# A one-core Perceiver kernel: the first self attention's softmax in two column halves, GpSimd's low parts placed by waits, and the second self attention's copies shared by two engines

## The chip, the cores and the metric

The kernel runs on one core of one Trainium2 chip. The metric is the device time of one execution in microseconds (us); lower is better. The core has five engines that run on their own and meet only through semaphores: TensorE (PE in the profile), VectorE (DVE), ScalarE (ACT), GpSimd (POOL) and SyncE (SP, which here only issues DMAs).

## What is computed

Two Perceiver layers on a latent array `x` of 64 tokens by 128 features, with a context of 6272 rows by 128. All in float32:

```
x = x + L0_xattn(_layernorm(x), ctx)     # one head over 6272 context rows
x = x + L0_attn(_layernorm(x))           # 16 heads of width 8, rotary, causal, softmax over 64 keys
x = x + L0_ffn(_layernorm(x))            # token groups sent to expert sets by argmax
x = x + L1_xattn(_layernorm(x), ctx)     # 16 heads over 6272 context rows, relative bias
x = x + L1_attn(_layernorm(x))           # 8 heads of width 128, rotary, causal, softmax over 64 keys
x = x + L1_ffn(_layernorm(x))            # 64 experts, top 8, and a shared one
```

The change touches the two self attentions, `L0_attn` and `L1_attn`:

```
scores = einsum('bhqd,bhkd->bhqk', q, k) * scale, masked causally
ex = exp(scores - max(scores)); attn = ex / (sum(ex) + 1e-08)
out = (attn @ v) @ w_out.T + b_out
```

## The kernel before, in words

Every engine has one program, written out by hand in the order in which it runs; `ready(name)` gives a semaphore, `wait_ge` waits for it and `then_inc` raises it. `chain` is VectorE's own semaphore, and `settle()` waits for it, so that an instruction reads what the one ahead of it wrote. The stages of the six blocks follow each other: each begins with a layer norm of the new `x` (`normalise` or `centre` on VectorE, with the power of minus one half on GpSimd, line 337, and the transpose of `xn` on TensorE, line 414).

Beside this chain of small steps runs side work for the second layer's cross attention, which needs the keys of all 6272 context rows cut into three bf16 parts. The keys are made in 13 units of 512 columns ("k" units, numbered 0 to 12 here), the relative bias in three more (13 to 15), the values in 25 units ("v"). Each engine does its share in slots between the steps of the chain, by calls of `fill(slot)`; the table `SLOTS` says which units stand in which slot. A key unit passes through five steps:

- TensorE's matmuls into one of three PSUM banks (line 458);
- ScalarE's copy of the high part, PSUM to bf16 (line 930);
- VectorE's rest, PSUM minus the high part (line 1060), in a buffer that is shown as `bias_tiles` and has four slots;
- ScalarE's copy of the middle part (line 911, `middle_parts`);
- GpSimd's low part, rest minus middle part (line 345, `low_parts`).

"High 8", "rest 8", "middle 8" and "low 8" below are these steps of key unit 8. VectorE's rest of unit i waits for low i - 4, whose buffer it takes. SyncE saves the parts to DRAM in three pieces (units 0 to 4, 5 to 8, 9 to 12) and loads them back stacked; each save waits for the low part of its last unit, and the next waits for the one before.

**The first self attention.** Its slots are b0 to b6: b0 "v", b1 "vk" (unit 6), b2 "k" (7), b3 "kk" (8, 9), b4 and b5 "h", "tk" (10 in two halves, 11), b6 "kb". After `qkv` and the rotary steps (VectorE, the last is line 1188), TensorE puts the scores of all 16 heads into one PSUM bank, 128 partitions by 512 columns (line 566). VectorE scales and masks them (line 1201), takes the row maxima (1204) and subtracts them (1206). ScalarE takes the exponential (955), TensorE transposes in four pieces of 128 columns (573), ScalarE copies these to SBUF (957), and TensorE multiplies by the values (580). VectorE then divides by the sums (lines 1213 to 1222) and TensorE multiplies by `w_out` (586). In the program of ScalarE the slot b3 stands ahead of the wait for `sb`. GpSimd runs one low part (2) behind the power of the second layer norm, waits for `rope0`, clears two buffers and runs low parts 3 to 9 as soon as their middle parts are there; then comes the third layer norm's power.

**The second self attention.** After the rotary steps of its first four heads on GpSimd (378) and of the last four on VectorE (1369), TensorE transposes heads 0 to 3 into bank 4 and heads 4 to 7 into bank 5 (line 822). ScalarE copies bank 4 (993) and VectorE bank 5 (1371), each 128 by 512; the scores (829) of heads 0 to 3 wait for the first copy, those of 4 to 7 for the second. Then follow VectorE's scaling, maximum and subtraction on 128 by 256 (1374, 1377, 1379) and ScalarE's exponential (995).

## Time and profile before

| | |
|---|---|
| time, median of 3 runs | 198.31 us (197.8 to 198.84) |
| the profiled execution's own time | 198.25 us |
| its span in the trace | 196.5 us |
| PE busy | 183.3 us (93%) |
| DVE busy | 134.1 us (68%) |
| ACT busy | 98.3 us (50%) |
| POOL busy | 26.2 us (13%) |
| granted clock of TensorE | full speed in all 40 slices |

The busy shares are averages over very different stages. PE's 93% contains 81 matmuls on zeros (24.6 us) that only fill gaps. From about 81 to 160 us the second cross attention keeps PE and DVE at work; before and after it small dependent steps follow each other, and there the chain of waits, not a share, tells what an instruction is worth. All times below are counted from the start of the span.

### The profile page before, as it was taken

Reading aid. Unit: us, or ns where it says so; the run is one execution under the profiler, and the core shown is the slowest. Engines: PE = TensorE matmul, PEld = TensorE weight load, DVE = VectorE, ACT = ScalarE, POOL = GpSimd, SP = SyncE. Lnnn points to the kernel's source line nnn. Section 1 sums busy time; section 2 is a strip of 40 time slices with the busy share of each in tenths; the row PEclk is TensorE's granted clock in tenths of the full one; section 3 lists DMA queues with packets and bytes.
Section 4 is the critical chain, followed back from the end, with each engine's and each line's share of the span. In section 5 each row is a group of like instructions: output and inputs, shape, how many; then the busy total and the mean of one; then the engine's idle time right before and its main releaser. Section 6 shows DMA issues by size and latency. Waiting matters only on the chain.

```text
span 196.5 us, 5444 instructions
## 1 busy us (share of the span) xinstructions
PE 183.3 (93%) x2252; PEld 118.6 (60%) x2252; DVE 134.1 (68%) x366; ACT 98.3 (50%) x205; POOL 26.2 (13%) x38
## 2 busy tenths in 40 slices
PE   7999998989989899999999999999998999979993
PEld 2456753334648678457777676866777756434372
DVE  1597457877655578798999989789993113855921
ACT  3245115554553356257575757466668642201940
POOL 2160013657542100000000000000000001201000
PEclk9999999999999999999999999999999999999999
DMA  6999999165986757777998369960000000000000
GB/s 207 418 328 290 339 450 424 52 189 217 202 319 160 264 146 224 201 191 181 408 201 199 96 168 301 422 267 0 3 5 0 3 3 0 0 3 0 0 0 10
DMA packets 15288, 33.84 MB, mean 172 GB/s; under 512 B 2064, under 2 KB 8528, under 8 KB 14481
## 3 DMA queue, kind: packets, MB, share of 16 engines
q1 hardware_dynamic: 15120, 33.37, 53.7%
q8 instruction: 18, 0.29, 0.6%
q10 hardware_dynamic: 144, 0.13, 0.3%
q14 instruction: 6, 0.05, 0.1%
HBM read 28.64 MB, written 4.85 MB: 170 GB/s over the span
## 4 chain that ended last, share of the span: by engine, by line
PE 69%; DVE 15%; issue 7%; ACT 6%; POOL 2%; POOLq 0%; DVEq 0%; ACTq 0%
PE PS L730 12%; PE PS L714 11%; PE PS L685 10%; PE PS L463 5%; PE PS L423 4%; PE PS L458 4%; DVE mx L1324 3%; PE PS L516 3%; PE PS L870 2%; DVE cols L1101 2%; ACT f L984 2%; PE PS L504 1%; ACT ctxN L1009 1%; DVE bias_tiles L1060 1%; PE PS L615 1%
## 5 line engine op out<-in xcount | busy, mean ns | idle before, releaser
L984 ACT ACTIVATE f<-PS 128x512 f32<-128x512 f32 (+1 forms) x104 | 52.3, 576 | 28.6 <-PE PS L714 27.6
L1324 DVE TENSOR_REDUCE mx<-PS 128x1 f32<-128x512 f32 (+1 forms) x104 | 62.5, 653 | 5.5 <-PE PS L685 4.2
L730 PE MATMUL PS<-f,v_ones 128*17 128x128 f32 x784 | 27.5, 274 | 0.1
L423 PE MATMUL PS<-zeros 128*128 128x512 bf16 x81 | 24.6, 414 | 1.1 <-POOL ones_row L349 1.1
L730 PEld LDWEIGHTS PS<-f,v_ones 128*17 128x17 f32 x784 | 20.2, 97 | 5.8 <-issue 3.1
L714 PE MATMUL PS<-q_stacked,k_parts 99*128 99x128 bf16 x196 | 18.9, 219 | 1.0 <-ACT f L984 1.0
L714 PE MATMUL PS<-q_stacked,ctxN 99*128 99x128 bf16 x196 | 19.5, 219 | 0.2 <-ACT f L984 0.2
L685 PE MATMUL PS<-k_parts,q_stacked 96*128 96x512 bf16 (+1 forms) x52 | 18.8, 370 | 0.0
L337 POOL TENSOR_TENSOR rstd<-vareps,first_sb 64x1 f32<-64x1 f32 x6 | 3.3, 545 | 116.5 <-DVE vareps L403 107.3
L685 PE MATMUL PS<-ctxN,q_stacked 96*128 96x512 bf16 (+1 forms) x52 | 18.0, 369 | 0.6 <-DVE mx L1324 0.2
L714 PEld LDWEIGHTS PS<-q_stacked,ctxN 99*128 99x128 bf16 x196 | 13.7, 97 | 6.1 <-issue 2.5
L714 PEld LDWEIGHTS PS<-q_stacked,k_parts 99*128 99x128 bf16 x196 | 13.2, 97 | 6.4 <-issue 2.7
L345 POOL TENSOR_TENSOR k_parts<-bias_tiles,k_parts 128x512 bf16<-128x512 f32 (+1 forms) x13 | 14.0, 1097 | 10.2 <-ACT k_parts L911 10.2
L463 PE MATMUL PS<-weight_sb,ctxT 128*128 128x128 f32 x98 | 14.4, 283 | 0.0
L423 PEld LDWEIGHTS PS<-zeros 128*128 128x128 bf16 x81 | 7.7, 106 | 10.5 <-issue 5.7
L924 ACT ACTIVATE v_ones<-PS 128x256 f32<-128x256 f32 (+1 forms) x25 | 9.3, 378 | 9.4 <-PE PS L463 8.8
L463 PEld LDWEIGHTS PS<-weight_sb,ctxT 128*128 128x128 f32 x98 | 12.6, 191 | 2.0 <-issue 0.4
L458 PE MATMUL PS<-ctxT,wk_turned 128*128 128x512 f32 (+2 forms) x30 | 13.6, 551 | 0.0
L930 ACT ACTIVATE k_parts<-PS 128x512 bf16<-128x512 f32 (+1 forms) x13 | 7.4, 569 | 12.4 <-PE PS L458 12.3
L911 ACT ACTIVATE k_parts<-bias_tiles 128x512 bf16<-128x512 f32 (+1 forms) x13 | 7.7, 599 | 4.6 <-DVE bias_tiles L1060 4.6
L1060 DVE TENSOR_TENSOR bias_tiles<-PS,k_parts 128x512 f32<-128x512 f32 (+1 forms) x13 | 8.1, 651 | 0.0
L1300 DVE COPY f<-PS 128x128 f32<-128x128 f32 x8 | 2.3, 284 | 7.7 <-PE PS L730 7.7
(289 smaller groups left out, 259.9 us busy)
## 6 DMA issues: line engine op xcount, KB each, us to landing
f<-f_dram SPq DMA_DIRECT2D x2, 2048.0 KB, 13.7
ctxT<-ctx_t_dram SPq DMA_DIRECT2D x5, 512.0 KB, 7.0
ctxN<-ctx_n_dram SPq DMA_DIRECT2D x5, 512.0 KB, 7.3
ctxT<-up_dram SPq DMA_DIRECT2D x2, 1024.0 KB, 7.9
scratch<-down_dram SPq DMA_DIRECT2D x2, 1024.0 KB, 9.4
k_rows<-k_parts SPq DMA_DIRECT2D x3, 640.0 KB, 6.2
k_parts<-k_rows SPq DMA_DIRECT2D x12, 144.0 KB
k_rows<-k_parts SPq DMA_DIRECT2D x3, 512.0 KB, 6.0
```

What stands on the lines that cost most here:

```text
L345: gp.tensor_tensor(out=part_dst(i, 2), in0=as_part(rest(i)[0:lanes(i, 2)], i), in1=part_dst(i, 1)[0:lanes(i, 2)], op=ALU.subtract).then_in ...
L423: pe.matmul(PS[:, bank, :], zeros[:, :], zeros[:, :].unsqueeze(1).to_broadcast([128, 4, 128]), start=True, stop=True)
L458: mm = pe.matmul(PS[:, bank, lo:hi], wk1[:, :], CT[:, c + lo:c + hi], start=True, stop=True)
L463: mm = pe.matmul(PS[:, bank, i * 128:i * 128 + 128], CT[:, t * 128:t * 128 + 128], we("wkv1")[:, D:2 * D], start=True, stop=True)
L685: mm = pe.matmul(PS[:, bank, 0:w], Q6[0:KR, hp * 128:hp * 128 + 128], k6[hp % STACKS][0:KR, c:c + w], start=True, stop=n > 0)
L714: mm = pe.matmul(PS[:, bank, i * 128:i * 128 + 128], k6[hp % STACKS][0:KR + ONES, t * 128:t * 128 + 128], Q6[0:KR + ONES, hp * 128:hp * 12 ...
L730: mm = pe.matmul(PS[32 * i:32 * i + 17, 6 + hp % 2, 0:128], VX[:, 4 * g + i, hp, :], Pr[:, k % PROB_SLOTS, i * 128:i * 128 + 128], start=( ...
L911: ac.activation(part_dst(i, 1), as_part(rest(i)[0:lanes(i, 1)], i), ACT.Copy).then_inc(ready("part_mid"), 1)
L924: ac.activation(VX[:, 2 * n:2 * n + w // 128, :, 0:16].rearrange("p t h d -> p (t h) d"), PS[:, bank, 0:w].rearrange("p (t d) -> p t d", d ...
L984: ac.activation(Pr[:, k % PROB_SLOTS, 0:w], PS[:, MAX_BANKS + k % ST_BANKS, 0:w], ACT.Exp).then_inc(ready("probs"), 1)
L1060: ve.tensor_tensor(out=as_part(rest(i)[0:p], i), in0=as_part(PS[0:p, bank, 0:w], i), in1=part_dst(i, 0), op=ALU.subtract).then_inc(ready(" ...
L1324: ve.tensor_reduce(mx1[:, b, n:n + 1], PS[:, k % MAX_BANKS, 0:w], X, ALU.max).then_inc(ready("part_max"), 1)
```

## The change

Three edits. In the first self attention VectorE's three softmax steps run twice, on 256 columns each, and ScalarE takes the exponential of each half when it is ready; the middle part of unit 6 and the high parts of units 8 and 9 stand ahead of, between and behind the two exponentials. TensorE's transposes of columns 0 to 255 wait for the first half and the others for the second. GpSimd's low parts get waits: 2 and 3 behind `xn`, 6 to 8 behind both halves of the scores, 9 behind `oTb` (line 1222's result). In the second self attention heads 6 and 7 are transposed into bank 7, ScalarE copies heads 4 and 5 and VectorE heads 6 and 7. The semaphores `sb`, `s1` become `self_scores`, and `eb`, `e1` become `self_exp`.

```diff
--- before.py
+++ after.py
@@ -361,12 +361,17 @@
                 gp.tensor_copy(near_id[r, 0:NEAR_KEYS], bc("bident")[r, r]).then_inc(ready("near_id"), 1)
             gp.wait_ge(ready("near_id"), 5)
             next(powers)
-            low_parts(2, 3)
+            gp.wait_ge(ready("xn"), 2)
+            low_parts(2, 4)
             gp.wait_ge(ready("rope0"), 1)
             gp.memset(c_in, 0.0).then_inc(ready("c_zeros"), 1)
             gp.memset(c_pg, 0.0).then_inc(ready("c_zeros"), 1)
             early = sum(u in SPLIT_OF for u in range(SLOT_UNITS["b5"][0]))
-            low_parts(3, early)
+            low_parts(4, 6)
+            gp.wait_ge(ready("self_scores"), 2)
+            low_parts(6, 9)
+            gp.wait_ge(ready("oTb"), 1)
+            low_parts(9, early)
             next(powers)
             gp.wait_ge(ready("xn"), 3)
             low_parts(early, len(SPLIT_COLS))
@@ -568,8 +573,9 @@
             pe.matmul(PS[0:T, 1, 0:D], ones_row[:, 0:T], ro("bout"), start=True, stop=False)
             fill("b3")
             keep_clock(4, 7)
-            pe.wait_ge(ready("eb"), 1)
             for c in range(4):
+                if c % 2 == 0:
+                    pe.wait_ge(ready("self_exp"), c // 2 + 1)
                 mm = pe.transpose(PS[:, 3, c * 128:c * 128 + 128], b_s[:, c * 128:c * 128 + 128], ident)
             mm.then_inc(ready("pTb_ps"), 1)
             fill("b4")
@@ -819,12 +825,14 @@
             for n in range(2):
                 pe.wait_ge(ready("rope1" if n else "rope1_first"), 2)
                 for h in range(4 * n, 4 * n + 4):
-                    mm = pe.transpose(PS[:, 4 + n, (h % 4) * 128:(h % 4) * 128 + 128], e_r[:, h * 128:h * 128 + 128], ident)
-                mm.then_inc(ready("qkT1_ps"), 1)
+                    bank = 7 if h >= 6 else 4 + n
+                    mm = pe.transpose(PS[:, bank, (h % 4) * 128:(h % 4) * 128 + 128], e_r[:, h * 128:h * 128 + 128], ident)
+                    if h in (3, 5, 7):
+                        mm.then_inc(ready("qkT1_ps"), 1)
 
             for h in range(H1):
                 if h % 4 == 0:
-                    pe.wait_ge(ready(f"qkT1_{h // 4}"), 1)
+                    pe.wait_ge(ready(f"qkT1_{h // 4}"), h // 4 + 1)
                 a, n = h // 4, h % 4
                 mm = pe.matmul(PS[64 * a:64 * a + 64, 6, n * T:n * T + T], e_qkT[:, h, 0:T], e_qkT[:, h, T:2 * T], start=True, stop=True)
             mm.then_inc(ready("s1_ps"), 1)
@@ -911,9 +919,9 @@
                     ac.activation(part_dst(i, 1), as_part(rest(i)[0:lanes(i, 1)], i), ACT.Copy).then_inc(ready("part_mid"), 1)
                     mids[0] += 1
 
-            def fill(slot):
-
-                for u in SLOT_UNITS[slot]:
+            def fill(slot, of=slice(None)):
+
+                for u in SLOT_UNITS[slot][of]:
                     kind, n = UNITS[u]
                     bank = 4 + u % 3
                     if kind == "v":
@@ -950,9 +958,12 @@
             fill("b0")
             fill("b1")
             fill("b2")
-            fill("b3")
-            ac.wait_ge(ready("sb"), 1)
-            ac.activation(b_s, b_s, ACT.Exp).then_inc(ready("eb"), 1)
+            middle_parts(7)
+            for half in range(2):
+                ac.wait_ge(ready("self_scores"), half + 1)
+                c = slice(half * 256, half * 256 + 256)
+                ac.activation(b_s[:, c], b_s[:, c], ACT.Exp).then_inc(ready("self_exp"), 1)
+                fill("b3", slice(half, half + 1))
             ac.wait_ge(ready("pTb_ps"), 1)
             ac.activation(b_pt, PS[:, 3, :], ACT.Copy).then_inc(ready("pTb"), 1)
             fill("b4")
@@ -991,8 +1002,10 @@
             ac.activation(e_vw, PS[:, 2, :], ACT.Copy).then_inc(ready("vw"), 1)
             ac.wait_ge(ready("qkT1_ps"), 1)
             ac.activation(e_qkT[:, 0:4, :].rearrange("p h c -> p (h c)"), PS[:, 4, :], ACT.Copy).then_inc(ready("qkT1_0"), 1)
-            ac.wait_ge(ready("s1"), 1)
-            ac.activation(e_s, e_s, ACT.Exp).then_inc(ready("e1"), 1)
+            ac.wait_ge(ready("qkT1_ps"), 2)
+            ac.activation(e_qkT[:, 4:6, :].rearrange("p h c -> p (h c)"), PS[:, 5, 0:256], ACT.Copy).then_inc(ready("qkT1_1"), 1)
+            ac.wait_ge(ready("self_scores"), 3)
+            ac.activation(e_s, e_s, ACT.Exp).then_inc(ready("self_exp"), 1)
 
 
             ac.wait_ge(ready("router_ps"), 1)
@@ -1198,12 +1211,15 @@
             s3 = b_s.rearrange("p (h t) -> p h t", h=PAIRS)
             fill("b1")
             ve.wait_ge(ready("sb_ps"), 1)
-            ve.scalar_tensor_tensor(out=s3, in0=PS[:, 2, :].rearrange("p (h t) -> p h t", h=PAIRS), scalar=float(HD) ** -0.5,
-                                    in1=bcast(co("causal0"), PAIRS), op0=ALU.mult, op1=ALU.add).then_inc(chain, one())
-            settle()
-            ve.tensor_reduce(b_mx, s3, X, ALU.max).then_inc(chain, one())
-            settle()
-            ve.tensor_tensor(out=s3, in0=s3, in1=bcast(b_mx, T, inner=True), op=ALU.subtract).then_inc(ready("sb"), 1)
+            for half in range(2):
+                c, h = slice(half * 256, half * 256 + 256), slice(4 * half, 4 * half + 4)
+                ve.scalar_tensor_tensor(out=s3[:, h], in0=PS[:, 2, c].rearrange("p (h t) -> p h t", t=T), scalar=float(HD) ** -0.5,
+                                        in1=bcast(co("causal0"), 4), op0=ALU.mult, op1=ALU.add).then_inc(chain, one())
+                settle()
+                ve.tensor_reduce(b_mx[:, h], s3[:, h], X, ALU.max).then_inc(chain, one())
+                settle()
+                ve.tensor_tensor(out=s3[:, h], in0=s3[:, h], in1=bcast(b_mx[:, h], T, inner=True), op=ALU.subtract)\
+                    .then_inc(ready("self_scores"), 1)
             fill("b2")
             fill("b3")
             ve.wait_ge(ready("ob_ps"), 1)
@@ -1367,8 +1383,8 @@
             ve.wait_ge(ready("rope1_mul"), 6)
             for a, op in ((0, ALU.subtract), (1, ALU.add)):
                 ve.tensor_tensor(out=t1[:, hs, a, :], in0=t1[:, hs, a, :], in1=t2[:, hs, a, :], op=op).then_inc(ready("rope1"), 1)
-            ve.wait_ge(ready("qkT1_ps"), 2)
-            ve.tensor_copy(e_qkT[:, 4:8, :].rearrange("p h c -> p (h c)"), PS[:, 5, :]).then_inc(ready("qkT1_1"), 1)
+            ve.wait_ge(ready("qkT1_ps"), 3)
+            ve.tensor_copy(e_qkT[:, 6:8, :].rearrange("p h c -> p (h c)"), PS[:, 7, 256:512]).then_inc(ready("qkT1_1"), 1)
             ve.wait_ge(ready("s1_ps"), 1)
             s3e = e_s.rearrange("p (h t) -> p h t", t=T)
             ve.scalar_tensor_tensor(out=s3e, in0=PS[:, 6, 0:256].rearrange("p (h t) -> p h t", t=T), scalar=1.0 / 128,
@@ -1376,8 +1392,8 @@
             settle()
             ve.tensor_reduce(e_mx, s3e, X, ALU.max).then_inc(chain, one())
             settle()
-            ve.tensor_tensor(out=s3e, in0=s3e, in1=bcast(e_mx, T, inner=True), op=ALU.subtract).then_inc(ready("s1"), 1)
-            ve.wait_ge(ready("e1"), 1)
+            ve.tensor_tensor(out=s3e, in0=s3e, in1=bcast(e_mx, T, inner=True), op=ALU.subtract).then_inc(ready("self_scores"), 1)
+            ve.wait_ge(ready("self_exp"), 3)
             ve.tensor_reduce(e_sum, s3e, X, ALU.add).then_inc(chain, one())
             settle()
             ve.reciprocal(e_rc, e_sum).then_inc(chain, one())
```

What stands in a row on ScalarE (ACT) from the high parts of unit 7 on to the middle parts 7 and 8, before (line 955 is the exponential, 957 the copy of the transposed probabilities):

```order
L930 ACTIVATE k_parts<-PS 128x512 [waits part_ps] x2
L911 ACTIVATE k_parts<-bias_tiles 128x512 [waits part_rest]
L930 ACTIVATE k_parts<-PS 128x512 [waits part_ps]
L955 ACTIVATE scratch<-scratch 128x512 [waits sb]
L957 ACTIVATE scratch<-PS 128x512 [waits pTb_ps]
L911 ACTIVATE k_parts<-bias_tiles 128x512 [waits part_rest] x2
```

And the same place in the changed kernel, from the high part of unit 7 on (lines 965 and 968 are the exponential and the copy, 938 and 919 the high and the middle parts):

```order
L938 ACTIVATE k_parts<-PS 128x512 [waits part_ps]
L919 ACTIVATE k_parts<-bias_tiles 128x512 [waits part_rest]
L965 ACTIVATE scratch<-scratch 128x256 [waits self_scores]
L938 ACTIVATE k_parts<-PS 128x512 [waits part_ps]
L965 ACTIVATE scratch<-scratch 128x256 [waits self_scores]
L938 ACTIVATE k_parts<-PS 128x512 [waits part_ps]
L968 ACTIVATE scratch<-PS 128x512 [waits pTb_ps]
L919 ACTIVATE k_parts<-bias_tiles 128x512 [waits part_rest] x2
```

Before, high 8, middle 6 and high 9 all stood ahead of the exponential; now middle 6 alone stands ahead of the first half's, high 8 between the halves, and high 9 behind the second, ahead of the copy.

On POOL the difference around the low parts of the first self attention, from the second layer norm's power to the third's (`rstd`), with the old lines marked - and the new ones +:

```order
 L337 TENSOR_TENSOR rstd<-vareps,first_sb 64x1 [waits ln_var,near_id]
+L345 TENSOR_TENSOR k_parts<-bias_tiles,k_parts 128x512 [waits part_mid,xn]
 L345 TENSOR_TENSOR k_parts<-bias_tiles,k_parts 128x512 [waits part_mid]
-L366 MEMSET scratch 128x1024 [waits rope0]
-L367 MEMSET scratch 64x256
-L345 TENSOR_TENSOR k_parts<-bias_tiles,k_parts 128x512 [waits part_mid] x7
+L367 MEMSET scratch 128x1024 [waits rope0]
+L368 MEMSET scratch 64x256
+L345 TENSOR_TENSOR k_parts<-bias_tiles,k_parts 128x512 [waits part_mid] x2
+L345 TENSOR_TENSOR k_parts<-bias_tiles,k_parts 128x512 [waits part_mid,self_scores]
+L345 TENSOR_TENSOR k_parts<-bias_tiles,k_parts 128x512 [waits part_mid] x2
+L345 TENSOR_TENSOR k_parts<-bias_tiles,k_parts 128x512 [waits part_mid,oTb]
```

Two low parts instead of one now stand ahead of the two clears, the first of them behind `xn`; of the seven behind the clears six are left, with waits at low 6 and low 9.

In the second self attention, ScalarE's queue of the changed kernel (1004 and 1006 are the copies of heads 0 to 3 and of 4 and 5, 1008 is the exponential; 1002 copies a product for the values):

```order
L1002 ACTIVATE ctxN<-PS 128x512 [waits vw_ps]
L1004 ACTIVATE ctxN<-PS 128x512 [waits qkT1_ps]
L1006 ACTIVATE ctxN<-PS 128x256 [waits qkT1_ps]
L1008 ACTIVATE ctxN<-ctxN 128x256 [waits self_scores]
L1013 ACTIVATE f<-PS,f 128x64 [waits rstd_both,router_ps]
```

Before, the exponential stood right behind the copy of heads 0 to 3; the copy of 256 columns has come between.

## Rows read from the trace of the kernel before

**Rows 1.** The page: the span, and the chain that ended last, by engine.

```profile
span 196.5 us, 5444 instructions
...
PE 69%; DVE 15%; issue 7%; ACT 6%; POOL 2%; POOLq 0%; DVEq 0%; ACTq 0%
```

**Rows 2.** The chain at the second layer norm (start us, us, what).

```profile
31.93 1.18 DVE xn L407
...
33.15 0.27 PE PS L414
```

**Rows 3.** Line 407 on DVE: duration in ns, min/median/max, first and last start.

```profile
L407 DVE TENSOR_SCALAR xn<-x,meanvar,rstd x4: 337/339/1168, 31.9 to 164.8; 64x128 f32<-64x128 f32 x4
```

**Rows 4.** Timeline there (start, us, engine, line, what, count).

```profile
30.39 1.98 PE L458 MATMUL PS<-ctxT,wk_turned 128*128 128x512 f32 x4
...
31.86 1.15 POOL L345 TENSOR_TENSOR k_parts<-bias_tiles,k_parts 128x512 bf16<-128x512 f32 x1
```

**Rows 5.** Timeline of POOL: low parts 3 to 5, 7 to 9, and the power.

```profile
37.34 3.38 POOL L345 TENSOR_TENSOR k_parts<-bias_tiles,k_parts 128x512 bf16<-128x512 f32 x3
...
44.61 3.38 POOL L345 TENSOR_TENSOR k_parts<-bias_tiles,k_parts 128x512 bf16<-128x512 f32 x3 [1.72 <-ACT k_parts L911]
48.55 0.54 POOL L337 TENSOR_TENSOR rstd<-vareps,first_sb 64x1 f32<-64x1 f32 x1 [0.56 <-DVE vareps L403]
```

**Rows 6.** The chain from the scores to the probabilities' copy.

```profile
40.54 0.60 ACT k_parts L930
...
41.66 0.49 ACT k_parts L930
42.15 0.53 ACT scratch L955
42.72 0.67 PE PS L573 x4
...
43.41 0.60 ACT scratch L957
```

**Rows 7.** Timeline of DVE in the first self attention.

```profile
35.70 0.42 DVE L1188 TENSOR_TENSOR scratch<-scratch 64x256 f32<-64x256 f32 x1
...
39.13 0.69 DVE L1201 SCALAR_TENSOR_TENSOR scratch<-PS,const_sb 128x512 f32<-128x512 f32 x1 [0.57 <-PE PS L566]
...
40.58 0.69 DVE L1206 TENSOR_TENSOR scratch<-scratch 128x512 f32<-128x512 f32 x1
...
45.60 0.22 DVE L1218 TENSOR_SCALAR scratch<-scratch 128x64 f32<-128x64 f32 x1
...
46.44 0.52 DVE L1222 TENSOR_TENSOR scratch<-scratch 128x64 f32<-128x64 f32 x1
```

**Rows 8.** Timeline of the second softmax: first of three DVE steps, the exponential.

```profile
172.65 0.42 DVE L1374 SCALAR_TENSOR_TENSOR ctxN<-PS,const_sb 128x256 f32<-128x256 f32 x1 [0.77 <-PE PS L829]
...
174.02 0.42 ACT L995 ACTIVATE ctxN<-ctxN 128x256 f32<-128x256 f32 x1 [2.86 <-DVE ctxN L1379]
```

**Rows 9.** Timeline of the two copies and the scores behind them.

```profile
170.57 0.60 ACT L993 ACTIVATE ctxN<-PS 128x512 f32<-128x512 f32 x1 [1.28 <-PE PS L822]
171.19 0.69 DVE L1371 COPY ctxN<-PS 128x512 f32<-128x512 f32 x1 [0.75 <-PE PS L822]
...
171.62 0.28 PE L829 MATMUL PS<-ctxN 128*64 128x64 f32 x2
...
171.94 0.27 PE L829 MATMUL PS<-ctxN 128*64 128x64 f32 x1
```

**Rows 10.** Timeline of DVE in the last block, GpSimd idle.

```profile
181.50 0.22 DVE L1401 TENSOR_TENSOR f<-f 128x64 f32<-128x64 f32 x1
```

**Rows 11.** The chain at the third layer norm.

```profile
48.41 0.70 DVE bias_tiles L1060
...
50.56 0.22 PE PS L414
```

**Rows 12.** Waits of SyncE's DMA queue, 20 to 90 us.

```profile
SPq L277 <- DMA k_rows<-k_parts: 14.6, 3, 5.9
```

## The prediction

> **What bounds the kernel now.** I read three views. First the page [rows 1]: the span is 196.5 us, and the chain that ended last runs through four engines; so outside the long cross attention an instruction is worth what it takes on that chain. Then the chain itself in the three stretches that the change touches, and last the timelines of the engines beside it, to see what stood ahead of a late instruction in its own queue. The reader is to see three things. At the second layer norm VectorE's `xn` takes 1.17 us where the same line takes 0.34 elsewhere [rows 2, 3], while GpSimd's low 2 runs beside it [rows 4]. In the first softmax VectorE is ready at 40.58 + 0.69 = 41.27, but ScalarE's exponential is reached in the chain only at 42.15, behind two copies of its own queue [rows 6, 7]. In the second self attention the scores of heads 4 to 7 start at 171.94, right after VectorE's copy of 512 columns ended at 171.19 + 0.69 = 171.88 [rows 9]. All three lie on the chain that ended last or directly feed it.
>
> **Term 1, low 2 behind `xn`.** Low 2 started at 31.86 and ended at 33.01; `xn` started at 31.93 and ended at 33.10 [rows 2, 4]. So `xn` was held until GpSimd let go. Without it: 31.93 + 0.34 = 32.27, which is 0.83 less. TensorE must be free as well: its four matmuls of slot a3 end at 30.39 + 1.98 = 32.37 [rows 4], and the transpose, which stood at 33.15 [rows 2], can start there. Gain 0.78 (between 0.78 and 0.83). The rotary steps, the scores and so on hang on this transpose and all come 0.78 earlier.
>
> The Trainium skill, SBUF — State Buffer, section "Who interferes with whom", says that VectorE and GpSimd share one port pair and that whichever starts first keeps it for its whole instruction. The trace agrees on this row, 1.168 against 0.339 us. The rule speaks against the change too: it lets a moved low part hold another operation of VectorE, and by it the sum would be that of rival (a), 0.82 instead of 1.66.
>
> What the move costs: low 2 now starts after 32.27, say 32.35, and low 3 follows; three low parts take 3.38 us, so one every 1.12, the last 1.15 long [rows 5]. Low 3 ends at 32.35 + 1.12 + 1.15 = 34.62. Line 1188, which reads two SBUF operands, moves from 35.70 to 34.92 [rows 7], 0.3 behind it. So this costs nothing; if low 3 came later by more than that, line 1188 would wait for its end, up to 1.1 us. Low 4 leads the row at 37.34 where low 3 stood, so it ends 1.12 + 0.78 earlier, and with it SyncE's first save of the keys, which unit 4 releases. SyncE then mostly waits for its own DMAs (14.6 us in three waits) [rows 12], so the keys come some 1.9 us earlier while TensorE wants them 1.4 earlier: the transfers stay hidden.
>
> **Term 2, the softmax in halves.** The trace of before has no such half in this stage, but the second self attention does the same three steps on 128 by 256: from line 1374's start at 172.65 to the exponential's start at 174.02 is 1.37 us for three steps and the hand-over, and the exponential takes 0.42 [rows 8]. The scores start 0.78 earlier, at 39.13 - 0.78 = 38.35 [rows 7]. The first half is ready at 39.72, the second at 41.09. That is later than a whole one would be (41.27 - 0.78 = 40.49): the split costs VectorE 0.6 us. ScalarE: middle 6 is done by then, the first exponential takes 39.72 to 40.14, high 8 was reached at 40.54 in the chain and its input comes 0.78 earlier, so it is done by about 40.8; ScalarE is idle when the second half comes. Second exponential 41.09 to 41.51. TensorE started 0.04 behind the exponential before (42.15 + 0.53 = 42.68, then 42.72), and four transposes took 0.67, of which the last is 0.27 long [rows 2, 6]; so one every 0.13, and the two that remain take 0.40: 41.55 to 41.95. ScalarE's copy could start at 41.97. Its queue has high 9 ahead, which goes in at 41.51; from one such copy to the next it took 42.15 - 41.66 = 0.49 [rows 6], so 42.00. Before it was 43.41. Gain 1.41 with term 1, so 0.63 for term 2.
>
> The two ends: if a half step took nearly what the whole one takes (0.69 and a gap of 0.03) [rows 7], the second half would come at 38.35 + 6 x 0.72 = 42.67, 1.58 later, and term 2 would be about -0.95. If half steps cost exactly half, the second would be ready 0.4 earlier, but the copy hardly gains, since TensorE still has the two halves' transposes and four matmuls on zeros ahead; so not over 0.7. I take 0.63, since the rows 8 are the same operations in the same shape.
>
> Behind it: VectorE's rests 7 to 9 end at about 43.0, rest 9 behind high 9, and line 1213 is due at 44.83 - 1.41 = 43.4; no wait. Low 6 starts at 41.15 instead of with middle 6, ends at 42.3, and low 7 waits for middle 7, which follows the copy: 44.61 - 1.41 = 43.2 [rows 5]. So lows 7 and 8 lie against VectorE's division exactly as before. Line 1222 took 0.52 where the same shape takes 0.22 with GpSimd idle [rows 7, 10]; low 8 ended at 44.61 + 1.12 + 1.15 = 46.88, and line 1222 at 46.96. It was held by low 8, not by low 9, so the wait of low 9 for `oTb` gains nothing here; were low 8 gone too, it would be 0.30. I take 0. Low 9 runs 45.65 to 46.8 and the power behind it is due at 48.55 - 1.41 = 47.14 [rows 5]: no delay.
>
> **Term 3, the second self attention's copies.** VectorE copies 256 columns instead of 512: 0.42 instead of 0.69 [rows 8, 9], so it ends at 171.61. ScalarE's second copy goes in 0.49 behind the first, at 171.06, and ends at 171.48. TensorE can start the scores of heads 4 to 7 when those of 0 to 3 are in: the last of these started at 171.62, and they follow each other by about 0.07, so 171.69 against 171.94 [rows 9]. Gain 0.25, the bounds 0 (if ScalarE's second copy waits) and 0.27.
>
> **Sum.** 0.78 + 0.63 + 0.25 = 1.66 us. From the profiled execution's own 198.25 (196.5 of span and 1.75 around it; the median of the runs is 198.31) this gives 196.6. After the first self attention everything up to the cross attention is a chain of such steps, so the 1.41 should arrive there, and that loop is paced by its engines, not by a clock time.
>
> **The rivals.** (a) *GpSimd takes the pair at another place.* Line 1218 at 45.60 started between lows 7 and 8: low 8 starts at 44.61 + 1.12 = 45.73, only 0.13 later [rows 5, 7]. Should the division come 0.15 later against the low parts, line 1218 waits for low 8: it ends at 46.96 instead of 45.82, 1.14 lost, and the 0.30 of line 1222 comes back, since low 9 now waits. Net 0.84: 197.4. For it: the margin is thin. Against: both sides hang on the same copy. Chance 0.10. The Trainium skill's rule in SBUF — State Buffer, "Who interferes with whom", would have it decided by who starts first; the trace agrees, since line 1218 started first and took only 0.22 us.
>
> (b) *The gain doesn't arrive.* Something with a fixed time swallows the 1.41 behind the stage, a key transfer or side work that has to be done anyway. Against: no DMA stands in the chain there, only small steps. For: the chain at the third layer norm already runs from the new `x` through rest 10 (48.41) and side matmuls to the transpose at 50.56 [rows 11], so side work does sit in it. The time would be 198.25 - 0.25 = 198.0. Chance 0.12.
>
> (c) *The halves win nothing*, because a half step or ScalarE's order costs more than I take. The time would be 198.25 - 0.78 - 0.25 = 197.2, and up to 198.2 at the bound above. Chance 0.07.
>
> (d) *Slower.* Low 9 now waits for `oTb`, and the power of the third layer norm is queued behind it on GpSimd; `xn`, the transpose and all of the next block wait for that power. The transpose stands at 50.56 - 1.41 = 49.15, so the power (0.54), `xn` (0.34) and low 9 (1.15) need low 9 to start by 47.1. I compute 45.65. Each us later than 47.1 is a us lost; from 48.8 on the whole change loses, and at 49.8 it is over 0.5% slower, 199.3 or more. That would need middle 9 some 4 us late on ScalarE. Chance 0.05.
>
> **How the numbers follow.** My forecast has 0.66; its own range is 196.1 to 197.0. A measurement of this kernel can tell about 0.5%, 1 us, from no change: the bound of faster is 197.3. Faster: 0.66, half of (a), half of (c), 0.75. Slower: (d), 0.05. Same: the rest, 0.20. The range: down to 196.1, where 0.30 of line 1222 and the upper bounds come in (0.05 + 0.07 + 0.02), up to 197.5, which takes in (a) and half of (c): 0.66 + 0.10 + 0.04, 8 in 10.
>
> **What would show it.** `xn` at the second layer norm at 0.34 us and low 2 behind it; the two exponentials at 0.42 us, the second starting near 41.1; the copy of the probabilities near 42.0; line 1222's successor still at about 0.5 us; the transpose of the third layer norm near 49.15; the first scores of the cross attention 1.4 us earlier than before; in the second self attention VectorE's copy at 0.42 and the scores of heads 4 to 7 without a gap. The prediction is wrong if a rival's place shows: a tensor operation of the division over 1 us long, a wait of ScalarE ahead of the second exponential, or the 1.4 us gone again at the start of the cross attention.

## The result, and the profile after

The changed kernel takes 196.84 us (median of 13 runs, 196.33 to 197.88) against 198.5 (13 runs of the kernel before), ratio 0.9914 with a 95% interval of 0.989 to 0.9938. The forecast was 196.6 us, with a range of 196.1 to 197.5. The profiled execution's span fell from 196.5 to 194.8 us.

The row of the line that makes `xn`, 412 now, with the minimum, median and maximum of one in ns, answers to [rows 3]:

```profile
L412 DVE TENSOR_SCALAR xn<-x,meanvar,rstd x4: 338/339/339, 32.1 to 163.4; 64x128 f32<-64x128 f32 x4
```

GpSimd's timeline from there (start in us, then the time of the group) answers to [rows 4, 5]:

```profile
32.53 2.28 POOL L345 TENSOR_TENSOR k_parts<-bias_tiles,k_parts 128x512 bf16<-128x512 f32 x2 [0.45 <-DVE xn L412]
...
36.69 2.27 POOL L345 TENSOR_TENSOR k_parts<-bias_tiles,k_parts 128x512 bf16<-128x512 f32 x2
41.15 1.16 POOL L345 TENSOR_TENSOR k_parts<-bias_tiles,k_parts 128x512 bf16<-128x512 f32 x1 [2.19 <-DVE scratch L1221]
43.24 2.27 POOL L345 TENSOR_TENSOR k_parts<-bias_tiles,k_parts 128x512 bf16<-128x512 f32 x2 [0.93 <-ACT k_parts L919]
45.67 1.15 POOL L345 TENSOR_TENSOR k_parts<-bias_tiles,k_parts 128x512 bf16<-128x512 f32 x1 [0.16 <-DVE scratch L1238]
47.19 0.54 POOL L337 TENSOR_TENSOR rstd<-vareps,first_sb 64x1 f32<-64x1 f32 x1 [0.36 <-DVE vareps L408]
```

No `xn` is held any longer: minimum and maximum are the same, where one took 1.168 us before. Low 2 waits for `xn`, low 6 for the second half's subtraction (line 1221), low 9 for line 1238. The last row is the power of the third layer norm.

ScalarE's timeline in the first softmax, which answers to [rows 6]:

```profile
39.85 0.42 ACT L965 ACTIVATE scratch<-scratch 128x256 f32<-128x256 f32 x1 [1.28 <-DVE scratch L1221]
40.18 0.58 ACT L938 ACTIVATE k_parts<-PS 128x512 bf16<-128x512 f32 x1
41.10 0.42 ACT L965 ACTIVATE scratch<-scratch 128x256 f32<-128x256 f32 x1 [0.34 <-DVE scratch L1221]
41.42 0.58 ACT L938 ACTIVATE k_parts<-PS 128x512 bf16<-128x512 f32 x1
42.05 0.60 ACT L968 ACTIVATE scratch<-PS 128x512 f32<-128x512 f32 x1
```

Each exponential starts as soon as its half is ready (it waited for VectorE), high 8 stands behind the first and high 9 behind the second, and the copy starts at 42.05 instead of 43.41 [rows 6]. VectorE's steps, which answer to [rows 7]:

```profile
38.48 0.42 DVE L1216 SCALAR_TENSOR_TENSOR scratch<-PS,const_sb 128x256 f32<-128x256 f32 x1 [0.57 <-PE PS L571]
...
39.39 0.43 DVE L1221 TENSOR_TENSOR scratch<-scratch 128x256 f32<-128x256 f32 x1
...
40.64 0.42 DVE L1221 TENSOR_TENSOR scratch<-scratch 128x256 f32<-128x256 f32 x1
...
44.23 0.22 DVE L1234 TENSOR_SCALAR scratch<-scratch 128x64 f32<-128x64 f32 x1
...
45.07 0.52 DVE L1238 TENSOR_TENSOR scratch<-scratch 128x64 f32<-128x64 f32 x1
```

Both halves' subtractions (line 1221) take 0.42 to 0.43 us, as the steps of the second softmax do [rows 8]. The division's last multiplication (line 1238) still takes 0.52 us. In the second self attention, against [rows 9]:

```profile
169.20 0.60 ACT L1004 ACTIVATE ctxN<-PS 128x512 f32<-128x512 f32 x1 [1.28 <-PE PS L829]
169.69 0.38 ACT L1006 ACTIVATE ctxN<-PS 128x256 f32<-128x256 f32 x1
169.82 0.42 DVE L1387 COPY ctxN<-PS 128x256 f32<-128x256 f32 x1 [0.75 <-PE PS L829]
169.85 1.13 PE L837 MATMUL PS<-ctxN 128*64 128x64 f32 x16
...
171.01 0.42 DVE L1390 SCALAR_TENSOR_TENSOR ctxN<-PS,const_sb 128x256 f32<-128x256 f32 x1 [0.77 <-PE PS L837]
```

The 16 matmuls of the scores run without a gap now; VectorE's copy has 256 columns and 0.42 us instead of 0.69.

**How small steps are measured here.** The effects asked for are 0.1 to 0.9 us, and single executions of one kernel differ by about 1 us, part of it at the very start: in the profiles of all these kernels the second layer norm's `xn` starts anywhere from 31.45 to 32.40, though the program is the same up to there. So I compare distances inside the trace. Each is read from one execution; how far it repeats is seen where nothing was changed: from the third to the fourth layer norm's `xn` it takes 16.59 to 16.60 us before, in the changed kernel and in nine of the kernels below. A tenth, with the same program there, took 16.84, so a single distance can also be off by 0.2. The stage that the change touches is the one from the start of `xn` of the second layer norm to that of the third ("the stage" below). Before it goes from 31.93 [rows 2] to 49.13, 17.20 us; in the changed kernel it goes from 32.11 to 47.76, 15.65 us:

```profile
32.11 0.34 DVE L412 TENSOR_SCALAR xn<-x,meanvar,rstd 64x128 f32<-64x128 f32 x1 [0.73 <-POOL rstd L337]
...
47.76 0.34 DVE L412 TENSOR_SCALAR xn<-x,meanvar,rstd 64x128 f32<-64x128 f32 x1
```

1.55 us of gain in the stage and 0.27 in the second self attention (from `xn` of the fifth layer norm, 164.80 before and 163.43 now, to line 1374, now 1390, at 172.65 [rows 8] and 171.01: 7.85 against 7.58) make 1.82; the profiled execution began this stage 0.18 later, which leaves 1.64 of the 1.7 by which the spans differ.

### The profile page after: what moved, and what is told of

It is laid out like the page before. It is cut to its first block, busy times and chain, and to the rows that moved or that the text cites. A ratio compares the mean times of both kernels' runs of the same rounds, so it can differ in the third digit from the quotient of the medians.

```text
span 194.8 us, 5452 instructions
## 1 busy us (share of the span) xinstructions
PE 183.0 (94%) x2252; PEld 118.6 (61%) x2252; DVE 133.4 (68%) x369; ACT 98.9 (51%) x207; POOL 26.3 (14%) x38
## 4 chain that ended last, share of the span: by engine, by line
PE 72%; DVE 13%; issue 7%; ACT 5%; POOL 1%; POOLq 0%; DVEq 0%; ACTq 0%
PE PS L736 12%; PE PS L720 11%; PE PS L691 11%; PE PS L463 5%; PE PS L428 5%; PE PS L468 5%; DVE mx L1340 3%; PE PS L521 3%; PE PS L878 2%; DVE cols L1114 2%; ACT f L995 2%; PE PS L509 1%; ACT ctxN L1022 1%; PE PS L621 1%; PE PS L642 1%
```

## The experiments

| kernel | ratio to before, 95% interval | the stage, us |
|---|---|---|
| before | 1 | 17.20 |
| changed | 0.9914 (0.989 to 0.9938) | 15.65 |
| only low 2, 3 behind `xn` | 0.9959 (0.9935 to 0.9983) | 16.37 |
| only halves and ScalarE's order | 1.0034 (1.0013 to 1.0054) | 18.12 |
| only the shared copies | 0.9968 (0.9947 to 0.9989) | 17.19 |
| changed, whole softmax | 0.9913 (0.9879 to 0.9948) | 15.89 |
| changed, ScalarE's old order | 0.9952 (0.993 to 0.9975) | 16.25 |
| changed, no `self_scores`, `oTb` waits | 0.9926 (0.99 to 0.9952) | 16.19 |
| changed, low 8 behind `oTb` | 0.9898 (0.9874 to 0.9923) | 15.44 |
| changed, low 3 beside the rotary addition | 0.9973 (0.9941 to 1.0006) | 16.52 |
| changed, no zero matmuls in b3 | 0.9932 (0.9907 to 0.9958) | 15.66 |
| changed, a clear ahead of line 1218 | 0.9981 (0.9958 to 1.0005) | 16.48 |
| low 8 version, `xn` transposed first | 0.9902 (0.9881 to 0.9923) | 15.45 |
| the same, low 11 behind `permT` | 0.9889 (0.9857 to 0.9921) | 15.44 |

**Only low 2 and 3 behind `xn`.**

```diff
             next(powers)
-            low_parts(2, 3)
+            gp.wait_ge(ready("xn"), 2)
+            low_parts(2, 4)
...
-            low_parts(3, early)
+            low_parts(4, early)
```

> The kernel before with one edit: GpSimd's low parts 2 and 3 run behind the wait for xn, the rest as before. My theory (term 1): xn of the second layer norm takes 0.34 us instead of 1.17, its transpose stands 0.6 to 0.8 us earlier, and the whole kernel gains 0.78 us, so a ratio near 0.996. Rival: the slack reappears behind the scores, since ScalarE's queue still holds high 8, middle 6 and high 9 ahead of the exponential; then the gain is below 0.3 us.

```profile
31.45 0.34 DVE L408 TENSOR_SCALAR xn<-x,meanvar,rstd 64x128 f32<-64x128 f32 x1 [0.73 <-POOL rstd L337]
```

The stage fell by 0.83 us, the whole hold, and the time by 0.4%; the rival is out. Term 1 stands as a term of its own.

**Only the halves.** The kernel before with the edits of the first softmax on VectorE, ScalarE and TensorE, and nothing on GpSimd (`low_parts(2, 3)` and `low_parts(3, early)` stay).

> The kernel before with the softmax in halves and ScalarE's new order, but GpSimd's low parts and the second self attention's copies as before. My theory: low 5 still runs until about 40.7 and holds the first half's subtraction (two SBUF operands) by 0.3 us, so this gives only about 0.3 us of the 0.7 (ratio near 0.998), and the first subtraction takes about 0.8 us instead of 0.43. Rival: low parts don't hold a subtraction with a broadcast operand; then the subtraction takes 0.43 us and the gain is 0.6 to 0.7 us.

A loss where I expected a gain: 0.92 us in the stage. The first subtraction took not 0.8 but 2.07 us. Timelines of VectorE and of GpSimd in this kernel:

```profile
39.79 2.07 DVE L1212 TENSOR_TENSOR scratch<-scratch 128x256 f32<-128x256 f32 x1
41.79 0.41 DVE L1207 SCALAR_TENSOR_TENSOR scratch<-PS,const_sb 128x256 f32<-128x256 f32 x1
```

```profile
37.09 4.49 POOL L345 TENSOR_TENSOR k_parts<-bias_tiles,k_parts 128x512 bf16<-128x512 f32 x4
```

Four low parts run in a row here, since ScalarE's new order brings middle 6 early and low 6 follows low 5 at once. The subtraction came up at 39.79, in low 5 (39.3 to 40.5), and ended at 41.86, after low 6 (41.58). So the halves by themselves are worse than nothing: they put an operation with two SBUF operands beside GpSimd's low parts. The theory named the right place, but a hold of 0.4 us where 1.65 were measured, because I had low 6 still at 41.7. In the kernel before, the subtraction of 512 columns came up at 40.58, in the last 0.14 us of low 5 (39.57 to 40.72), and took its usual 0.69.

**Only the shared copies.** The edits of the second self attention alone.

> The kernel before with the second self attention's copies shared by two engines and nothing else. My theory (term 3): the scores of heads 4 to 7 start without a gap, the kernel gains 0.25 to 0.28 us (ratio near 0.9987), all of it between the first transposes and the scores of the second self attention. Rival: ScalarE's second copy or the transposes into bank 7 come late and the gap stays; then 0.

The stage is unchanged (17.19), and from the fifth layer norm's `xn` (164.68) to the first softmax step (172.26) it is 7.58 us against 7.85, so 0.27 gained, as in the changed kernel:

```profile
172.26 0.42 DVE L1378 SCALAR_TENSOR_TENSOR ctxN<-PS,const_sb 128x256 f32<-128x256 f32 x1 [0.77 <-PE PS L831]
```

The ratio's interval contains this (0.9986), though its middle is lower.

**Order or split.** Two kernels: the changed one with whole steps of 512 columns in ScalarE's new order, and with halves in ScalarE's old order.

```diff
...
             middle_parts(7)
-            for half in range(2):
-                ac.wait_ge(ready("self_scores"), half + 1)
-                c = slice(half * 256, half * 256 + 256)
-                ac.activation(b_s[:, c], b_s[:, c], ACT.Exp).then_inc(ready("self_exp"), 1)
-                fill("b3", slice(half, half + 1))
+            ac.wait_ge(ready("self_scores"), 2)
+            ac.activation(b_s, b_s, ACT.Exp).then_inc(ready("self_exp"), 2)
+            fill("b3")
...
```

The part that is left out makes VectorE's three steps whole again, as in the kernel before.

> The changed kernel with the first softmax whole again (three VectorE steps and one exponential on 512 columns), but ScalarE's new order: middle 6 ahead of the exponential, high 8 and 9 behind it. Theory A (order): the gain of term 2 comes from taking the two high parts out of the exponential's way, and the halves give nothing; then the scores are ready near 40.6, the exponential ends near 41.3 and the time is within 0.2 us of the changed kernel (ratio to before 0.991 to 0.993). Theory B (split): the overlap of the halves is the gain; then this kernel loses 0.4 us or more against the changed one (ratio 0.994 or more).

```diff
-            middle_parts(7)
+            fill("b3")
             for half in range(2):
                 ac.wait_ge(ready("self_scores"), half + 1)
                 c = slice(half * 256, half * 256 + 256)
                 ac.activation(b_s[:, c], b_s[:, c], ACT.Exp).then_inc(ready("self_exp"), 1)
-                fill("b3", slice(half, half + 1))
```

> The changed kernel with ScalarE's old order: high 8, middle 6 and high 9 all ahead of the two exponentials of 256 columns. Theory A (order): high 9's input comes near 40.7, so the first exponential starts near 41.3 and the second near 41.7; the copy of the probabilities comes 0.4 us later than in the changed kernel and the time is 0.4 us higher (ratio to before near 0.9935). Theory B (split): the halves alone keep the gain; then the time equals the changed kernel's within 0.1 us.

The stage is 15.89 us with whole steps and 16.25 with the old order, against 15.65 with both edits and 16.37 with neither (the kernel with only low 2 and 3 behind `xn`; it lacks the later waits too, but its low 6 started at 40.43, when its subtraction had ended at 39.96). So the order alone gives 0.48, the split alone 0.12, both 0.72: two thirds are the order's, and the split is worth 0.24 once the order is right. With whole steps high 8 and high 9 still stand ahead of the copy, which starts 10.17 us after `xn` instead of 9.94:

```profile
40.47 0.63 ACT L963 ACTIVATE scratch<-scratch 128x512 f32<-128x512 f32 x1 [2.21 <-DVE scratch L1217]
41.01 1.07 ACT L938 ACTIVATE k_parts<-PS 128x512 bf16<-128x512 f32 x2
41.96 0.60 ACT L966 ACTIVATE scratch<-PS 128x512 f32<-128x512 f32 x1
```

With halves in the old order, ScalarE's timeline has the copy 10.53 us after `xn` (32.02), 0.59 later than in the changed kernel, where I had expected 0.4:

```profile
41.30 0.72 ACT L965 ACTIVATE scratch<-scratch 128x256 f32<-128x256 f32 x2
42.55 0.60 ACT L967 ACTIVATE scratch<-PS 128x512 f32<-128x512 f32 x1 [0.53 <-PE PS L579]
```

Theory A was right in the larger part, but the split is not nothing; at the level of whole runs (0.9913 and 0.9914) it can't be seen, in the trace it can.

**The two late waits.**

```diff
-            low_parts(4, 6)
-            gp.wait_ge(ready("self_scores"), 2)
-            low_parts(6, 9)
-            gp.wait_ge(ready("oTb"), 1)
-            low_parts(9, early)
+            low_parts(4, early)
```

> The changed kernel without GpSimd's waits for self_scores and oTb: low parts 4 to 9 run as soon as their middle parts are there. My theory: these two waits give nothing; low 6 runs from about 38.6, lows 7, 8 and 9 in a row from 43.2, line 1222's successor is held by low 8 as before (0.52 us), the time equals the changed kernel's within 0.1 us. Rival: low 6, started earlier, holds a subtraction of the halves (two SBUF operands) at 39.4 until its end near 39.8 and the second half comes up to 0.4 us late; then the time is 0.3 to 0.4 us higher.

My theory fell. The stage is 0.54 us longer. VectorE's timeline:

```profile
38.99 0.97 DVE L1217 TENSOR_TENSOR scratch<-scratch 128x256 f32<-128x256 f32 x1
```

Low 6 now ran from about 38.5 to 39.67 and held the first half's subtraction by 0.55, which passes through to the second half. It is the same event as in the kernel with the halves alone, shortened since low 2 and 3 are out of the way. From the probabilities' copy (42.18) to the third `xn` (47.90) it takes 5.72 us against 5.71 in the changed kernel, and the multiplication 0.53, so it is `self_scores` that carries the 0.54, and `oTb` nothing. Whole runs can't tell this: the ratios are 0.9926 and 0.9914, with intervals that overlap.

**Low 8 behind `oTb`, low 9 behind `xn`.**

```diff
-            low_parts(6, 9)
+            low_parts(6, 8)
             gp.wait_ge(ready("oTb"), 1)
-            low_parts(9, early)
+            low_parts(8, 9)
             next(powers)
             gp.wait_ge(ready("xn"), 3)
-            low_parts(early, len(SPLIT_COLS))
+            low_parts(9, len(SPLIT_COLS))
```

> The changed kernel with low 8 moved behind the wait for oTb and low 9 behind the third layer norm's power and xn. My theory: line 1222's successor, held by low 8 now, falls from 0.52 to 0.22 us, everything behind comes 0.30 us earlier, the time is 0.3 us below the changed kernel's (ratio to before near 0.990). Rival: the power or a rest waits for the later low parts and eats the 0.30; or the multiplication takes 0.52 us for a reason of its own and nothing changes.

```profile
44.67 0.22 DVE L1238 TENSOR_TENSOR scratch<-scratch 128x64 f32<-128x64 f32 x1
45.50 0.28 DVE L1182 TENSOR_TENSOR x<-PS,x 64x128 f32<-64x128 f32 x1 [0.61 <-PE PS L592]
```

The multiplication takes 0.22, so it was low 8 that held it. Of the 0.30, 0.21 arrive in the stage; line 1182 waits 0.61 us instead of 0.53 for the product, in front of which TensorE has three matmuls on zeros that end at 45.1. The time is 196.7 us, ratio 0.9898.

**Low 3 beside the rotary addition.**

```diff
-            gp.wait_ge(ready("xn"), 2)
+            gp.wait_ge(ready("part_rest"), 5)
             low_parts(2, 4)
```

> The changed kernel with low parts 2 and 3 started behind rest 4 instead of behind xn, so that low 3 runs from about 34.9 to 36.0 beside the rotary addition of line 1188 (two SBUF operands, at 35.05). If whoever starts first holds the pair for its whole instruction, that addition takes about 1.0 us instead of 0.42, and the time is 0.6 us above the changed kernel's (ratio near 0.9945). Rival: only VectorE's operations with one SBUF source, such as xn, are held; then it stays at 0.42 us and the time is the changed kernel's.

```profile
34.79 1.27 DVE L1201 TENSOR_TENSOR scratch<-scratch 64x256 f32<-64x256 f32 x1
```

The two low parts started at 33.52 and low 3 ended at 33.52 + 2.27 = 35.79, the addition at 36.06: it was held, 0.85 us more, and the stage is 0.87 longer, where I had expected about 0.6. An operation with two SBUF operands is held just as `xn` is.

**A clear on VectorE ahead of the addition of 1e-8**, the operation that stands on line 1218 in the kernel before.

```diff
             settle()
+            ve.memset(b_t1[:, 0:256], 0.0).then_inc(chain, one())
+            settle()
             ve.tensor_scalar(b_ot[:, 0:T], b_on[:, T:2 * T], 1e-8, None, ALU.add).then_inc(chain, one())
```

> The changed kernel with one clear of 128 by 256 on VectorE (0.2 to 0.3 us) ahead of the division's first operation on SBUF alone (line 1218 of before), so that low 8 starts first. This is rival (a) of the prediction brought about. If it holds, that operation takes 1.0 to 1.2 us instead of 0.22, the multiplication at the end falls from 0.52 to 0.22, and the stage is 0.9 to 1.1 us longer than in the changed kernel (ratio to before near 0.9965). Otherwise only the clear's own 0.2 to 0.3 us are lost, less 0.0 to 0.3 that the multiplication waits less.

```profile
44.49 0.27 DVE L1234 MEMSET scratch<- 128x256 f32 x1
44.79 0.94 DVE L1236 TENSOR_SCALAR scratch<-scratch 128x64 f32<-128x64 f32 x1
45.77 0.55 DVE L1238 RECIPROCAL scratch<-scratch 128x64 f32<-128x64 f32 x1
46.35 0.22 DVE L1240 TENSOR_TENSOR scratch<-scratch 128x64 f32<-128x64 f32 x1
```

Rival (a) brought about: counted from `xn` (32.27 here) the operation came 0.40 us later than in the changed kernel (12.52 against 12.12), in low 8, took 0.94 us instead of 0.22, and the multiplication fell to 0.22. That is 0.40 + 0.72 - 0.30 = 0.82, and the stage is 0.83 us longer, a little less than expected, since part of the hold was over when the operation came up. The ratio of the whole runs, 0.9981 (0.9958 to 1.0005), is higher than the trace's 0.72 + 0.27 us against before would give (0.995); why is open.

**No zero matmuls in b3.** The line `keep_clock(4, 7)` is taken out.

> The changed kernel without the four matmuls on zeros (0.86 us on TensorE) between the side matmuls of slot b3 and the transposes of the probabilities. They stand in the chain that ended last now. My theory: the transposes of columns 256 to 511 have to wait for the second exponential (41.5) anyway, so the first two move ahead and the last two stay; 0 to 0.1 us gained, and the clock stays at full speed. Rival: TensorE's own queue, not VectorE's halves, is what bounds the copy now; then the copy comes 0.3 us or more earlier.

In the changed kernel the chain that ended last goes through them:

```profile
38.80 1.91 PE PS L463 x4
40.71 0.86 PE PS L428 x4
41.58 0.45 PE PS L579 x4
42.03 0.02 issue
42.05 0.61 ACT scratch L968
```

Without them the first two transposes move to 40.55, the last two stay at 41.58 behind the second exponential, the copy stays at 42.05 and the stage at 15.66:

```profile
40.55 0.38 PE L578 MATMUL PS<-first_sb,scratch 128*128 128x128 f32 x2
41.58 0.44 PE L578 MATMUL PS<-first_sb,scratch 128*128 128x128 f32 x2 [0.64 <-ACT scratch L964]
```

The granted clock stayed at full speed in this stretch (1.00 from 38 to 43 us). In the changed kernel TensorE's zeros ended at 41.57 and the second exponential at 41.52, and ahead of the copy the transposes at 42.03 and high 9 on ScalarE at 42.00. The chain shows the one that came last, and removing it uncovers the next. The next stage was 0.24 us longer in this profile (16.84 against 16.60, both to the fourth `xn`), where the group of 96 small bias matmuls took 1.22 us instead of 0.98; why is open, and I give it no weight.

**A faster version.** In the changed kernel `xn` of the third layer norm is ready at 48.1, and its transpose starts at 49.13, behind bias unit 13's 32 matmuls. Two kernels move it ahead; the second also holds low 11.

```diff
-            fill("b6", slice(1, 2))
-            keep_clock(2, 2)
...
             transpose_xn(pe, 2)
+            fill("b6", slice(1, 2))
             keep_clock(2, 2)
```

> The version with low 8 behind oTb and low 9 behind xn, and in addition TensorE transposes xn of the third layer norm ahead of bias unit 13 instead of behind it (the two matmuls on zeros between them move along, two go). Theory: the transpose stands right behind xn, 1.0 us earlier; the unit's 0.97 us then lies ahead of the next product, so 0.4 to 0.5 us are gained, ratio to before near 0.988. Rival: the unit is wanted so soon by the steps behind it (rest, middle, high) that the chain of the bias units sets the pace and nothing is gained.

The transpose started 0.39 us after `xn` instead of 1.37, 0.98 earlier, and VectorE's first step behind the product 2.21 us after `xn` instead of 2.68; but from the third to the fourth `xn` nothing was gained (16.61 against 16.60):

```profile
50.10 1.17 DVE L1248 TENSOR_TENSOR scratch<-scratch,cols 128x64 f32<-128x64 f32 x1
```

The comparison that makes `permT` had moved into low 11. So:

```diff
             gp.wait_ge(ready("xn"), 3)
-            low_parts(9, len(SPLIT_COLS))
+            low_parts(9, 11)
+            gp.wait_ge(ready("permT"), 1)
+            low_parts(11, len(SPLIT_COLS))
```

> The version that transposes xn of the third layer norm first, with one more wait on GpSimd: low parts 11 and on run behind permT. In the version without it the comparison that makes permT (two SBUF operands) took 1.17 us instead of 0.22, beside low 11. Theory: with the wait it takes 0.22 again and the 0.45 us of the earlier transpose come through: from the third layer norm's xn to the fourth's 16.15 us instead of 16.6, the time near 196.1, ratio to before 0.987 to 0.989. Rival: the bias units' own chain (rest, middle, high, then the middle part that waits for low 12) sets the pace of this stage, and it stays at 16.4 us or more.

```profile
50.57 0.23 DVE L1250 TENSOR_TENSOR scratch<-scratch,cols 128x64 f32<-128x64 f32 x1
50.72 0.68 DVE L1072 TENSOR_TENSOR scratch<-PS,bias_tiles 128x512 f32<-128x512 f32 x1
```

It is 0.23 again, and from the third to the fourth `xn` it takes 47.84 to 64.11, 16.27 us: 0.33 of the expected 0.45. Where the rest went is open. The time is 196.32 us, ratio 0.9889 (0.9857 to 0.9921). Its middle is the lowest of all, but the interval overlaps those of the changed kernel and of the low 8 version; the gains of 0.21 and 0.33 us are shown by the trace.

## Why the prediction was right, and where it was not

The medians of the runs fell by 1.66 us, the sum of the prediction to the hundredth. That much agreement is luck: the interval of the ratio spans 1.2 to 2.2 us, and the trace has 1.55 + 0.27 = 1.82. The terms have to be judged one by one.

**Term 1, 0.78.** Right, at the upper of its two bounds: `xn` took 0.34 us, and the transpose started at 32.51, 0.40 us behind the start of `xn` where I had taken 0.44 for TensorE's matmuls ahead of it; alone it gave 0.83 in the stage. Low 3 ended before the rotary addition at 35.05, which stayed at 0.42 us, as worked out. SyncE's first save of the keys came at 37.87 instead of 39.63, 1.76 earlier (I had 1.9), and no DMA stands in the chain from 30 to 90 us.

**Term 2, 0.63.** The size was a little low: 0.72. The two halves' six steps took 2.62 us from line 1216's start to the second exponential, where I had 2.74. The working of ScalarE's queue, with high 9 and the transposes arriving together at 42.0, fits (42.05, in an execution that was 0.18 late; so 0.13 earlier than worked out, by the 0.12 of the steps). What the prediction did not separate is shown by the experiments: 0.48 is the order's.

**GpSimd's later waits.** Here lies what the prediction missed. Its sentence "Low 6 starts at 41.15 instead of with middle 6, ends at 42.3" came true to the hundredth (41.15, 42.31), but it gives the wait no price: the term was put at nothing. I compared low 6 with that of before, which started at 41.74, where middle 6 stood behind high 8. The change itself moves middle 6 ahead, and without the wait low 6 would follow low 5 at 38.5 and hold the first subtraction: 0.54 us, and 1.65 us of hold where all low parts run one place later (2.07 instead of 0.42). The forecast came out right since the wait is part of the change, so term 2 is worth its 0.72 only together with it. That low 9's wait gives nothing, and that the multiplication's 0.30 goes with low 8, was right.

**Term 3, 0.25.** Right: 0.27, its upper bound, in the changed kernel and alone.

**The rivals.** (a) did not happen by itself: the addition of 1e-8 (line 1234 now) started at 44.23, 0.13 us ahead of low 8, the margin that I had computed; brought about, it costs 0.83 (I had 0.84). One reading in it was wrong: line 1218 did not start between lows 7 and 8 but in the last 0.16 us of low 7 (44.61 to 45.76), and took only its usual 0.22 us. Against low 8 it did start first, as the prediction says; against low 7 it did not, and was not held either, so this row alone doesn't settle who wins. (b) is out: the first of the cross attention's maxima starts at 69.10 instead of 70.46, 1.36 earlier, as `xn` of the third layer norm is (1.37), and from the third `xn` to the fourth it takes 16.60 us in both kernels. (c) is out for the changed kernel: the half steps took 0.42 to 0.43 us each. The kernel with the halves alone did lose, by 0.92, but for another reason than the one in (c): GpSimd's low parts. (d): low 9 ran at 45.67 to 46.82 and the power at 47.19, 0.36 us later, on time.

## What to carry to other kernels

When side work on GpSimd shares a stage with a chain of small VectorE steps on SBUF, place each GpSimd instruction by a wait for the step that it may not overlap (here elementwise steps with one or two operands in SBUF; reductions and reciprocals ran beside it at their usual time), and recompute its start after every reordering of the engine that feeds it: a change elsewhere can slide it onto a step that was free. Look in the in-order queue of each engine for side work that stands ahead of a chain step whose input is already there; moving that gave 0.48 us here, and splitting the step then 0.24 more. A chain that ended last names one of several near ties, so try its removal before counting on it.

## What the runs showed of the hardware

An elementwise VectorE operation (`TENSOR_TENSOR` or `TENSOR_SCALAR`) with its operands in SBUF that came up in the middle of a GpSimd subtraction of 128 by 512 did not end before that subtraction, and with one exception, below, it ended less than 0.3 us after it. This holds whether it had one SBUF source (`xn`, 1.17 instead of 0.34 us; the addition of a constant, 0.94 instead of 0.22) or two (0.97 and 1.27 instead of 0.42). One that came up in the last 0.16 us of the subtraction took its usual time (line 1206, 0.69; line 1218, 0.22).

Not every operation on SBUF is held. In the kernel before, the row maxima of 128 by 512 and the reciprocal ran inside low 5 (39.57 to 40.72) and low 8 (45.72 to 46.88):

```profile
39.86 0.69 DVE L1204 TENSOR_REDUCE scratch<-scratch 128x8 f32<-128x512 f32 x1
...
45.85 0.55 DVE L1220 RECIPROCAL scratch<-scratch 128x64 f32<-128x64 f32 x1
```

With GpSimd idle the same two take 0.69 (whole softmax, at 38.89) and 0.55 (low 8 behind `oTb`, at 44.08). Operations that read PSUM kept their time as well: line 1060's rests took 0.67 to 0.69 us in either case. GpSimd's subtraction itself took 1.14 to 1.18 us throughout. The Trainium skill, SBUF — State Buffer, "Who interferes with whom", draws the line at the same place: two SBUF inputs contend, `tensor_scalar` can, one SBUF input outside the two-port modes does not, and `tensor_reduce` never does on this chip. The runs agree in all four.

The exception is that such an operation can also lose its turn between two GpSimd instructions in a row: the subtraction of 128 by 256 that came up in low 5 at 39.79 waited for low 6 as well (2.07 us), while the multiplication of 128 by 64 that came up in low 8 in the kernel before ended at 46.96, as low 9 had begun (46.83). What decides this, the moment or the shape, is open; no run varied one alone.
